# Rotary projections halved, set-up steps spread over the first batch, and a wider last batch in a two-layer transformer kernel

**Profiler page.** How to read it: one execution, slowest core, us unless ns; L and a number is a source line. 1 busy time by engine, 2 the same in 40 slices (tenths; PEclk the granted TensorE clock), 3 DMA queues, 4 the chain that set the end, 5 groups by cost and what they waited for, 6 DMA issues and landing times. The chain is left out here.

```text
span 1150.1 us, 15788 instructions
## 1 busy us (share of the span) xinstructions
PE 950.4 (83%) x5228; PEld 529.0 (46%) x5228; DVE 756.2 (66%) x1426; ACT 669.2 (58%) x1202; POOL 451.0 (39%) x573
## 2 busy tenths in 40 slices
PE   2355778999899999999999999989988997876545
PEld 0222113544365555655564465546544655564432
DVE  5426568766877777788778867786788544664232
ACT  1322556566776576667757766676668575545223
POOL 0442103113471352564176417541642535353530
PEclk8555699999999989999999999999999997999555
DMA  8254103000310040114002401140010001100100
GB/s 223 55 127 101 38 28 68 29 1 2 76 30 31 12 102 1 34 40 102 1 1 73 92 5 30 38 95 1 16 38 4 22 4 27 33 7 0 33 0 9
DMA packets 60335, 46.96 MB, mean 41 GB/s; under 512 B 18800, under 2 KB 56528, under 8 KB 58720
## 3 DMA queue, kind: packets, MB, share of 16 engines
q1 hardware_dynamic: 60256, 45.97, 16.5%
HBM read 30.73 MB, written 14.73 MB: 40 GB/s over the span
## 5 line engine op out<-in xcount | busy, mean ns | idle before, releaser
L1161 DVE TENSOR_REDUCE negmax<-scores_for_max 128x2 f32<-128x1024 f32 x256 | 312.4, 1220 | 77.3 <-PE scores_for_max L741 74.5
L949 ACT ACTIVATE probs<-scores 128x1024 f32<-128x1024 f32 x256 | 262.2, 1024 | 99.2 <-PE scores L760 93.3
L1478 POOL TENSOR_TENSOR acc<-acc,scaled 128x512 f32<-128x512 f32 x56 | 73.3, 1309 | 267.4 <-ACT scaled L1033 267.4
L499 PE MATMUL expert_units<-hb_hi,e_lo 128*128 128x512 f32 x256 | 129.1, 504 | 24.9 <-DVE mu L1244 14.2
L818 PEld LDWEIGHTS shared_ab<-eo,mu 128*128 128x128 f32 x1024 | 129.3, 191 | 35.7 <-issue 25.9
L818 PE MATMUL shared_ab<-eo,mu 128*128 128x128 f32 x1024 | 140.4, 280 | 5.6 <-ACT scaled L1033 3.3
L770 PE MATMUL weighted_values<-probs,vaug 128*32 128x512 f32 x1024 | 142.9, 633 | 0.6 <-ACT probs L949 0.5
L985 ACT ACTIVATE th<-expert_units 128x512 f32<-128x512 f32 x128 | 76.4, 597 | 101.6 <-PE expert_units L501 100.3
L1244 DVE SCALAR_TENSOR_TENSOR mu<-th,expert_units 128x512 f32<-128x512 f32 x128 | 87.6, 685 | 70.8 <-ACT th L985 70.0
L1250 DVE TENSOR_TENSOR mu<-mu,expert_units 128x512 f32<-128x512 f32 x128 | 87.6, 685 | 65.4 <-PE expert_units L501 64.7
L741 PE MATMUL scores_for_max<-ks,qs 48*128 48x512 bf16 x512 | 105.4, 408 | 28.7 <-DVE negmax L1161 27.4
(11 more groups left out here) (212 smaller groups left out, 1585.6 us busy)
## 6 DMA issues: line engine op xcount, KB each, us to landing
parts_d<-parts SPq DMA_DIRECT2D x16, 384.0 KB, 2.5
qs<-parts_d SPq DMA_DIRECT2D x16, 384.0 KB, 5.7
ks<-parts_d SPq DMA_DIRECT2D x16, 384.0 KB, 9.6
w<-in_L_ffn_w SPq DMA_DIRECT2D x16, 256.0 KB, 3.6
parts_d<-parts SPq DMA_DIRECT2D x16, 256.0 KB, 2.9
xp<-in_L_attn_x SPq DMA_DIRECT2D x8, 256.0 KB, 3.0
probs<-in_L_ffn_w_kernel SPq DMA_DIRECT2D x2, 1024.0 KB, 9.0
parts_d<-parts SPq DMA_DIRECT2D x16, 128.0 KB, 2.7
```

Source lines behind the costliest of these rows:

```text
L499: nc.tensor.matmul(out_ap, w_lo, x_hi, start=True, stop=False)
L949: nc.scalar.activation(probs[:, kt % 2, j, :, :].rearrange("p m s -> p (m s)"), se[:, :], ACT.Exp)\
L1161: V.tensor_reduce(negmax[:, g % 2, :, n], sm[:, :].rearrange("p (m s) -> p m s", m=2), AX, ALU.max, negate=True)\
```

**Old kernel.**

| | before |
|---|---|
| median of 3 runs | 1150.47 us (1148.97 to 1152.23) |
| the profiled execution | 1151.87 us, span 1150.1 us |
| PE (TensorE) busy | 950.4 us, 83% |
| DVE (VectorE) busy | 756.2 us, 66% |
| ACT (ScalarE) busy | 669.2 us, 58% |
| POOL (GpSimd) busy | 451.0 us, 39% |
| mean granted TensorE clock | 0.898 |

**Task.**

```python
# layer 0
h = layernorm(x) * (1 + ca) + sa
qkv = einsum('bsd,ed->bse', h, w_qkv)        # 16 heads of 8
q, k = rope(q), rope(k)                      # t * cos + t2 * sin, t2 = pairs turned: (-t[1::2], t[0::2])
x = x + ga * (softmax(q k^T) v) @ w_out
h = layernorm(x) * (1 + cb) + sb
x = x + gb * sum_e weight_e(h) * ((silu(h @ w0_e) * (h @ w1_e)) @ wo_e)   # 8 experts, 256 wide, top 2 by weight
# layer 1
h = layernorm(x) * (1 + ca) + sa             # gated unit with a 256 x 256 softmax over channels
qk = silu(normed @ W_qk + b_qk); q = qk * gamma0 + beta0; k = qk * gamma1 + beta1
x = x + ga * ((v * rowsum(softmax(q^T k / 512)) * gate) @ W_out + b_out + h)
h = layernorm(x) * (1 + cb) + sb
x = x + gb * (gelu(h @ w1_b + b1) @ w2_b + b2)                            # one expert for each batch
```

**Patch.** It has five parts, and a new order table for every engine.

1. The weight rows are loaded so that the two members of a rotary pair lie in the two partition halves. One projection of q and one of k remain; the turn is two half-height multiplications that read the other half. The projection of v is made in one float32 matmul per tile, from unsplit weights.
2. The set-up (high and low parts of the large weights, second modulation rows, small constants) becomes single steps with places in the order, each consumer waiting for its own semaphore.
3. The first batch's stacked q and k are loaded in GROUPS parts, and the score passes wait for their group.
4. In the last batch the expert units use four banks, those of the two score passes, gate and up two each; `th` has two buffers in all batches.
5. In the last batch `x2`, `mod` and `qkgb` run on VectorE, not on GpSimd.

```diff
-    ("P", "proj"): [(n,) for n in range(4)],
-    ("P", "rot"): [(n,) for n in range(4)],
+    ("P", "proj"): [(n,) for n in range(2)],
+    ("P", "rot"): [(n,) for n in range(2)],
...
-        th = sb("th", [P, S])
+        th = sb("th", [P, 2, S])
...
+        def stack_loaded(eng, b, groups=range(GROUPS)):
+            if b == 0:
+                if 0 in groups:
+                    eng.wait_ge(s_first, 64)
+                if 1 in groups:
+                    eng.wait_ge(s_rest, 64 * (GROUPS - 1))
+            elif b > 0:
+                after(eng, "p_stack", b - 1, 64)
...
+        def w0p(b, u):
+            return se[:, 512 * (u % 2):512 * (u % 2 + 1)] if b == LAST else wp[:, :]
+        def w1p(b, u):
+            return sm[:, 512 * (u % 2):512 * (u % 2 + 1)] if b == LAST else wp[:, :]
...
+            rows = a["L0_attn_w_qkv"].rearrange("(h c i two) k -> c two i h k", c=3, two=2, i=HD // 2)
             for c in range(2):
-                const(raw_qkv[:, c, :], rows[c])
+                for two in range(2):
+                    const(raw_qkv[HALF * two:HALF * (two + 1), c, :], rows[c, two])
...
+                if b == 0:
+                    for g in range(GROUPS):
+                        at = slice(GP * g, GP * (g + 1))
+                        for n, dst in enumerate((qs, ks)):
+                            for m in range(2):
+                                sp.dma_start(dst[HALF * m:HALF * m + STACK, 0, at, :].rearrange("x p s -> x (p s)"),
+                                             parts_d[n, :, m, GP * g * S:GP * (g + 1) * S]).then_inc(s_rest if g else s_first, 16)
+                    return
...
-                after(pe, "p_lo", b, 1)
+                after(pe, "p_hT", b, 1)
                 bank_free(pe, M1_USES, b, "P", "v")
                 for t in range(NT):
                     at = slice(t * P, (t + 1) * P)
-                    last = mm3(m1[:, at], hp_hi[:, at], hp_lo[:, at], wp_hi[:, 4, :], wp_lo[:, 4, :])
+                    last = nc.tensor.matmul(m1[:, at], hp[:, at], wv[:, :], start=True, stop=True)
...
             def w0(b, u):
...
-                after(pe, "b_mu", b, u)
-                mm3(w0p[:, :], e0_hi[:, at], e0_lo[:, at], hb_hi[:, :], hb_lo[:, :]).then_inc(sig["b_w0"], 1)
+                if b == LAST:
+                    after(pe, "b_u", b, max(u - 1, 0))
+                else:
+                    after(pe, "b_mu", b, u)
+                mm3(w0p(b, u), e0_hi[:, at], e0_lo[:, at], hb_hi[:, :], hb_lo[:, :]).then_inc(sig["b_w0"], 1)
...
+            def e0_high(b):
+                if b == 0:
+                    act.wait_ge(s_c2, 16 * N_LATE)
+                    nc.scalar.activation(e0_hi[:, :], raw0, ACT.Copy).then_inc(s_e0h, 1)
...
             def rot(b, n):
-                kind, part = n // 2, n % 2
                 after(dve, "p_proj", b, n + 1)
-                after(dve, "p_sum", b, kind)
-                V.tensor_tensor((rot1, rot2)[part][:, :], m1[:, :], (cosT, sinT)[part][:, :], ALU.mult)\
-                    .then_inc(sig["p_rot"], 1)
+                after(dve, "p_sum", b, n)
+                V.tensor_tensor(rot1[:, :], m1[:, :], cosT[:, :], ALU.mult)
+                V.tensor_tensor(rot2[0:HALF, :], m1[HALF:P, :], sinT[HALF:P, :], ALU.mult)
+                V.tensor_tensor(rot2[HALF:P, :], m1[0:HALF, :], sinT[0:HALF, :], ALU.mult).then_inc(sig["p_rot"], 1)
...
+                ("B", "x2"): last_only(gated_sum, dve, V), ("C", "mod"): last_only(second_modulation, dve, V),
+                ("C", "qkgb"): last_only(q_and_k, dve, V)}, {("P", "rot"): split_weights})
...
+            def e1_low(b):
+                if b == 0:
+                    pool.wait_ge(s_e1h, 1)
+                    G.tensor_tensor(e1_lo[:, :], raw1, as_f32(e1_hi[:, :]), ALU.subtract).then_inc(s_e1, 1)
```

More of the change, by code:

```diff
@@ L8 @@
 NB, S, D = 8, 512, 128
+LAST = NB - 1
 P = 128
@@ L63 @@
 SLOTS = {
[L64 to L79, removed]
@@ L263 @@
[L263 to L268 removed]
+    ("P", "load"): dict(sp=(1, 6, 13, 16, 30, 46, 61, 74)),
@@ new lines @@
+    ("P", "stats"): dict(dve=(25, 42, 47, 63, 130, 258, 369, 474)),
+    ("P", "rstd"): dict(pool=(1, 5, 19, 28, 46, 87, 123, 155)),
+    ("P", "xn"): dict(act=(1, 34, 42, 55, 124, 252, 364, 469)),
+    ("P", "xT"): dict(pe=(1, 5, 9, 126, 282, 430, 593, 761)),
+    ("P", "hT"): dict(act=(10, 35, 43, 101, 188, 280, 384, 490)),
+    ("P", "lo"): dict(pool=(2, 12, 22, 41, 69, 98, 132, 166)),
+    ("P", "proj"): dict(pe=(3, 4, 7, 8, 113, 120, 272, 277, 294, 343, 442, 447, 604, 683, 772, 855)),
+    ("P", "rot"): dict(dve=(39, 43, 46, 49, 107, 112, 199, 202, 212, 241, 297, 301, 400, 457, 513, 567)),
@@ new lines @@
+    ("P", "v"): dict(pe=(2, 6, 13, 131, 359, 535, 706, 868), act=(19, 39, 91, 177, 265, 371, 477, 582)),
+    ("P", "split"): dict(act=(22, 40, 45, 47, 95, 114, 185, 200, 219, 237, 293, 319, 406, 458, 518, 568), pool=(4, 13,
+        21, 25, 36, 40, 63, 70, 76, 82, 101, 109, 136, 150, 171, 186)),
+    ("P", "split2"): dict(act=(33, 41, 46, 51, 99, 122, 189, 205, 222, 243, 299, 330, 408, 464, 529, 572), pool=(6,
+        14, 23, 26, 37, 45, 64, 73, 78, 84, 105, 112, 139, 152, 174, 188)),
+    ("P", "split3"): dict(pool=(10, 15, 24, 29, 39, 47, 67, 74, 81, 88, 108, 115, 149, 158, 185, 190)),
@@ new lines @@
+    ("A", "pvT"): dict(pe=(53, 70, 93, 112, 147, 192, 223, 261, 299, 331, 380, 412, 439, 480, 539, 583, 605, 665, 712,
+        739, 775, 834, 873, 903, 936, 974, 1049, 1063, 1095, 1144, 1170, 1194)),
+    ("A", "onorm"): dict(dve=(78, 90, 97, 106, 129, 153, 171, 192, 216, 234, 263, 278, 295, 322, 364, 386, 399, 446,
+        473, 487, 511, 553, 577, 590, 611, 635, 683, 691, 714, 745, 761, 773)),
+    ("A", "load"): dict(sp=(22, 32, 48, 54, 68, 83, 95, 107)),
+    ("A", "vcopy"): dict(pool=(7, 35, 59, 91, 125, 161, 194, 218)),
@@ new lines @@
+    ("A", "wog"): dict(dve=(75, 175, 274, 347, 429, 559, 684, 750)),
+    ("B", "load"): dict(sp=(12, 38, 50, 63, 76, 92, 104, 112)),
+    ("B", "oT"): dict(pe=(115, 264, 415, 587, 742, 906, 1066, 1195)),
+    ("B", "ot"): dict(act=(94, 175, 272, 379, 480, 580, 681, 782)),
+    ("B", "y"): dict(pe=(117, 265, 428, 590, 750, 909, 1069, 1196)),
+    ("B", "x1"): dict(dve=(109, 196, 288, 391, 493, 594, 694, 777)),
+    ("B", "stats"): dict(dve=(110, 198, 289, 392, 494, 595, 695, 779)),
+    ("B", "rstd"): dict(pool=(38, 62, 96, 130, 164, 195, 219, 247)),
@@ new lines @@
+    ("B", "xn"): dict(act=(100, 183, 283, 386, 484, 587, 684, 784)),
+    ("B", "xT"): dict(pe=(128, 281, 443, 606, 760, 923, 1076, 1200)),
+    ("B", "hT"): dict(act=(102, 187, 289, 393, 489, 590, 686, 786)),
+    ("B", "lo"): dict(pool=(42, 66, 102, 135, 165, 197, 222, 249)),
+    ("B", "gate"): dict(pe=(132, 284, 452, 612, 764, 930, 1081, 1202)),
+    ("B", "logits"): dict(dve=(116, 205, 302, 404, 502, 607, 703, 782)),
+    ("B", "top"): dict(dve=(118, 207, 305, 405, 503, 614, 704, 785)),
+    ("B", "route"): dict(act=(106, 192, 297, 399, 499, 602, 692, 791)),
@@ new lines @@
+    ("B", "x2"): dict(pool=(57, 95, 128, 160, 193, 217, 242, 243), dve=(11, 14, 15, 16, 17, 18, 19, 833)),
+    ("C", "load"): dict(sp=(3, 51, 67, 80, 96, 105, 111, 116)),
+    ("C", "loadu"): dict(sp=(20, 65, 78, 86, 100, 109, 113, 118)),
+    ("C", "loadd"): dict(sp=(4, 57, 71, 85, 98, 110, 114, 119)),
+    ("C", "stats"): dict(dve=(194, 286, 389, 489, 599, 698, 771, 835)),
+    ("C", "rstd"): dict(pool=(60, 97, 129, 162, 198, 220, 244, 264)),
+    ("C", "xn"): dict(act=(179, 286, 391, 493, 600, 687, 780, 837)),
@@ new lines @@
+    ("C", "mod"): dict(pool=(61, 100, 134, 167, 200, 223, 245, 248), dve=(2, 3, 4, 8, 9, 10, 13, 838)),
+    ("C", "stats2"): dict(dve=(200, 299, 402, 510, 625, 705, 776, 839)),
+    ("C", "rstd2"): dict(pool=(65, 106, 137, 170, 201, 225, 246, 267)),
+    ("C", "xn2"): dict(act=(197, 304, 400, 510, 619, 696, 783, 838)),
+    ("C", "xT"): dict(pe=(301, 492, 645, 813, 991, 1107, 1199, 1265)),
+    ("C", "nT"): dict(act=(202, 326, 423, 528, 635, 714, 785, 839)),
+    ("C", "lo"): dict(pool=(72, 113, 143, 176, 206, 229, 251, 269)),
@@ new lines @@
+    ("C", "sim"): dict(pe=(424, 588, 754, 926, 1059, 1152, 1227, 1272)),
+    ("C", "simmax"): dict(dve=(285, 390, 497, 604, 689, 752, 805, 851)),
+    ("C", "simexp"): dict(act=(278, 382, 487, 596, 679, 749, 807, 846)),
+    ("C", "simsum"): dict(dve=(287, 393, 500, 609, 693, 755, 808, 853)),
+    ("C", "out"): dict(pe=(433, 597, 767, 939, 1071, 1163, 1234, 1273)),
+    ("C", "res"): dict(dve=(291, 395, 505, 613, 697, 757, 812, 854)),
+    ("C", "stats3"): dict(dve=(293, 397, 507, 617, 699, 758, 813, 855)),
@@ new lines @@
+    ("C", "rstd3"): dict(pool=(99, 133, 168, 199, 221, 237, 257, 271)),
+    ("C", "xn3"): dict(act=(288, 392, 498, 606, 688, 757, 815, 847)),
+    ("C", "xT3"): dict(pe=(454, 609, 782, 959, 1084, 1173, 1244, 1274)),
+    ("C", "nT3"): dict(act=(295, 394, 502, 612, 690, 760, 816, 848)),
+    ("C", "up"): dict(pe=(457, 464, 477, 483, 613, 626, 633, 640, 786, 796, 801, 810, 962, 967, 972, 985, 1086, 1092,
```

(196 more changed lines are left out.)

326 lines of the change are left out of this document (119 added, 207 removed), and 175 rows, old and new, of tables (SLOTS, act).

**Effect.** The edit saved 2.4% of the run time.

The changed kernel took 1124.18 us (median of 4 runs, 1121.43 to 1125.82) beside 1151.35 us of the kernel before on the same occasions. The ratio is 0.9759, with a 95% interval of 0.9724 to 0.9793: 27 us faster.

What follows compares the result with a forecast made beforehand. The prediction took TensorE to bound the middle and one batch's chain the two ends. Terms of 12 us (middle), 18 (start), 5 (four banks) and 6 (VectorE passes) summed to 41 us, so 1109 us, range 1088 to 1132.

Steps and rivals of the forecast that it cites:

- TensorE is the limit in the middle: Middle, 460 to 590 us: TensorE, busy 126.70 of 130 us, sets the pace; less work there gains 12 us.
- 16 projections fewer: Middle: 16 of 32 projections go, 25 us of TensorE; VectorE's added 11 us finds room; 12 us counted.
- the 18 us forecast: Start, where the chain of one batch sets the pace: earlier rotation, fewer rotations and a smaller load gain 18 us.
- The 10 us given to the set-up steps: Start: with the low parts moved off VectorE's way, the first rotation comes about 10 us earlier.
- 9 to rotations and load: Start: two rotations fewer and a load of one group alone take off about 9 us more.
- The 38.49 to 47 us that the forecast gave to low parts: Start: VectorE spends this stretch on low parts while the first projection waits for its rotation.
- The last batch was given 11 us: Last batch: four banks, 5 us, and passes moved from GpSimd to VectorE, about 6 us.
- Five were for four banks: Last batch, 1040 to 1070 us: a single bank makes each unit wait for VectorE; four banks give 5 us.
- Six were for nine passes on VectorE instead of GpSimd: Last batch, second layer: passes take 0.66 us instead of 1.26; about nine of twelve on the chain, about 6 us.
- The way to the other side: New order leaves TensorE waiting on fuller VectorE; 6 us lost in each of eight batches, about 1157 us; slower: 0.04.

**Why the forecast of the time came out right and its sum did not.**

The forecast was 1109 us, within 1088 to 1132; 1124.2 was measured. The direction and the range held. Of the 41 us of the sum 27 came.

**Main cause.** The largest part of the gain, about 15 us, comes from the new order table, for which the sum had no term; on the balance it shows as an earlier first batch. The parts were put into the kernel before one after another, each time on top of the last; the sixth line is a variant of the fifth and is not in the seventh:

| kernel | ratio to the kernel before | first gate, us |
|---|---|---|
| before | 1 | 192.4 |
| halved projections | 1.0051 (1.0021 to 1.0082) | 191.2 |
| and four banks | 1.0017 (0.9983 to 1.0051) | 188.8 |
| and set-up in single steps, first stack by groups | 0.9988 (0.996 to 1.0016) | 182.3 |
| and the new order table | 0.9911 (0.9872 to 0.9951) | 171.9 |
| variant of this: last batch's output weights scaled later on GpSimd | 0.9857 (0.9824 to 0.989) | 169.1 |
| the changed kernel: also v in one pass and the last batch's steps on VectorE | 0.9759 (0.9724 to 0.9793) | 168.9 |

The first three parts together show no gain. The table brings 9 us as it was first put in and 15 us in the variant, in which GpSimd no longer waits for the last output weights ahead of other steps, and 10 to 13 of the 23.5 us at the first gate. Against the variant the last line brings the other 11 us. Single executions scatter: the four banks are not yet in use at the first gate, and the two kernels with the table are the same up to there, so steps of 2 or 3 us in the last column mean nothing.

From the first gate to the end the kernels before and after need 957.7 and 955.0 us. That is a balance and not a stretch in which nothing changed: with the new table but without the last line's parts it was 967.6 and 964.0 us. That a lead at the first gate reaches the end is supported by one run: with the first stack loaded at once again, and one low part put back ahead of the first rotation, the first gate was 4.9 us later and the end 5.3, in single traces, and the ratio 0.9796 (0.9749 to 0.9842), an interval that overlaps with the changed kernel's.

**"TensorE is the limit in the middle" was the step that failed.** It was read off 126.70 busy of 130 us, and 16 projections fewer were given 12 us. They gave none. With the halved projections alone in the old order TensorE was busy 931.4 us instead of 950.4 and the kernel took 1.0051 (1.0021 to 1.0082) of its time. With every projection made twice in the changed kernel it took 1123.1 us, ratio 0.9755, no more than without. From 460 to 590 us the changed kernel has TensorE busy 119.57 us where it was 126.70. By the waits, what holds the pace is the back and forth between engines in a fixed order: score matmuls, VectorE's reduction over the same banks, the next matmuls. No run took that wait away, so this is read from the traces and not shown. TensorE's idle time ahead of them went from 28.7 us to 40.8 with the halved projections and is 39.5 us in the changed kernel:

```profile
L832 PE MATMUL scores_for_max<-ks,qs 48*128 48x512 bf16 x512 | 105.2, 407 | 39.5 <-DVE negmax L1301 36.1 <-DMA ks<-parts_d 1.4 <-ACT probs L1076 1.1
```

The records of successive matmuls overlap (in the first projections of the changed kernel they are 0.63 us long and start 0.43 us apart), so a nearly full row of busy time can still leave room. The Trainium skill, "Perfetto Trace Analysis", section "Identifying the Most-Contended Engine", says that matmul busy time is a poor measure of how close a kernel is to TensorE's limit because matmuls are pipelined. These runs agree: 23.3 us more of busy time in one group added 4.4 us to the engine's and nothing to the kernel's.

**The start was worth more than the 18 us forecast, and from other causes.** The first rotation did come 8 us earlier (38.93 for 47.06 us), the first score matmul 16.6 us and the first gate 23.5 us. The 10 us given to the set-up steps and 9 to rotations and load put all of it into code; in the old order the set-up in single steps and the load by groups changed the ratio from 1.0017 to 0.9988, some 3 us, within the noise. The rest needed the new order of the first batch's steps. The forecast took the order table for a given and had no term for it. The load by groups was the better half of the code: undone, it made the first scores wait 7.42 us more for their data, while the low part ahead of the rotation ran in idle time of VectorE: the first rotation moved by 0.5 us and the loads' issue by 0.6. The 38.49 to 47 us that the forecast gave to low parts were in good part a wait too: the first of them took 5.02 us, beside a GpSimd pass, and 0.69 us in the changed kernel.

**The last batch was given 11 us.** Five were for four banks: in the old order they shortened the stretch from the last gate until the last batch's `x2`, the result of its first layer, is ready by 1.4 us (88.0 to 86.6). In the changed kernel that stretch is 63.8 us instead of 89.5, which looks like a large gain and is mostly moved work: the new order finishes the second layers of the fourth to the sixth batch earlier. The sixth batch's output was stored at 999.39 us before, in that stretch, and now at 966.36, ahead of the last gate; the fourth's at 800.58 instead of 853.82. From first to last gate the old order needed 781.4 us, the new one 803.4. Six were for nine passes on VectorE instead of GpSimd: in the old order the move showed no gain (1.001 against 0.9988). In the changed kernel the time from `x2` to the end is 87.8 us, before 86.75. Two things ate the term. GpSimd's order has the scaling of the output weights, which waits 10.26 us for its load, ahead of the low part that the hidden projections need; with the scaling moved behind, the projections waited 5.84 us for VectorE instead and the kernel took 1125.1 us, the same within the noise. And a VectorE pass is not always 0.69 us: beside GpSimd passes the q and k passes took 1.65 to 1.76 in the changed kernel.

**The way to the other side** was that TensorE would wait on a fuller VectorE. It was named and priced at 48 us in all. TensorE's idle time ahead of the score matmuls did rise, by 11 us, which is about what had been counted as gain in the middle. With the halved projections alone the kernel even lost half a per cent.

**Left open.** The last 11 us, from 0.9857 to 0.9759, are v in one pass and the last batch's steps on VectorE under the new order, together; neither was run alone there. The traces give v the larger part. At the last gate nothing of the last batch's VectorE steps has run; the two kernels with v by split weights are there at 975.8 and 978.8 us, and three with v in one pass and the same early start (the changed kernel, the one with the projections doubled, the one with the output weights scaled later) at 972.3, 971.3 and 966.9 us. That is 7 us on the mean, out of five single traces. The kernels with the new order and the last batch on GpSimd also had places for these steps that no one had tuned: in both TensorE waited over 13 us for the seventh batch's output weights, in the changed kernel 7.85. So their end is longer than it need be.

**What to carry to other kernels.**

In a pipeline that walks fixed orders, busy time taken off the fullest engine is worth nothing until a run shows it: double that work instead, and if the time stays, the engine is not the limit. Cut both traces at the same event, and ask where the lead is gained and whether it is kept; here one cut said that on balance the middle, however full, had given next to nothing. Such a balance can hide parts that cancel, so put the parts in one after another as well. When a change comes with a new order table, give the table a term of its own.

**What was not expected of the hardware.**

The same VectorE instruction takes very different times with GpSimd busy beside it. `wh_lo`, 128x512, took 5.02 us in the kernel before, from 38.49 us on, beside GpSimd's `e_lo` pass, and 0.69 us in the kernel after, with GpSimd idle:

```profile
38.46 4.50 POOL L1353 TENSOR_TENSOR e_lo<-probs,e_hi 128x2048 fp32r<-128x2048 f32 x1 [3.86 <-ACT wout L900]
```

In the last batch of the kernel after, two passes of one size ran one behind the other, the first against GpSimd's 1.27 us pass:

```profile
1041.47 1.27 POOL L1581 TENSOR_TENSOR x<-x,b 128x512 f32<-128x512 f32 x1
1041.54 1.76 DVE L557 TENSOR_TENSOR hc<-xcn,crow 128x512 f32<-128x512 f32 x1 [1.87 <-ACT xcn L1056]
1043.33 0.69 DVE L559 TENSOR_TENSOR hc<-hc,crow 128x512 f32<-128x512 f32 x1
```

The Trainium skill, "SBUF — State Buffer", section "SBUF: two separate sides", says that the two engines share a port pair which whoever starts first holds for the whole instruction, and that a VectorE operation with two inputs in SBUF needs it while a GpSimd operation reads SBUF. These lines agree: the slow passes have both inputs in SBUF, and 1.76 us is close to the 1.20 us that GpSimd's pass had left and the 0.69 of the pass alone; for `wh_lo` it was 4.47 and 0.69 against 5.02. The trace cannot show the port itself.
